# Fillers ahead of matmul steps by streamed rows, gates in two steps and a new step order in a fused four-layer kernel

**Trace summary.** How to read it: one execution, slowest core, us unless ns; L and a number is a source line. 1 busy time by engine, 2 the same in 40 slices (tenths; PEclk the granted TensorE clock), 3 DMA queues, 4 the chain that set the end, 5 groups by cost and what they waited for, 6 DMA issues and landing times.

```text
span 334.2 us, 8659 instructions; the slowest of 8 cores (326.1 to 334.2 us)
## 1 busy us (share of the span) xinstructions
PE 318.0 (95%) x3514; PEld 276.7 (83%) x3514; DVE 193.7 (58%) x764; ACT 154.8 (46%) x342; POOL 59.4 (18%) x72
## 2 busy tenths in 40 slices
PE   2999999999999999999999999999999999999994
PEld 2598578479878889899988888789988878999994
DVE  2553243379158997988858783834555393543621
ACT  3323433362442643704335674581626626943830
POOL 3202029240070200012003100303202020020000
PEclk9975996795559999999999968999996997999998
DMA  5878142251000000000338100000000000000000
GB/s 96 191 189 227 27 108 80 55 162 48 0 2 2 3 2 0 4 2 2 101 108 253 34 2 0 3 2 2 3 2 0 3 0 2 3 2 0 20 2 18
DMA packets 10252, 14.69 MB, mean 44 GB/s; under 512 B 2490, under 2 KB 6546, under 8 KB 10084
## 3 DMA queue, kind: packets, MB, share of 16 engines
q1 hardware_dynamic: 10212, 14.14, 16.0%
HBM read 13.82 MB, written 0.31 MB: 42 GB/s over the span
## 4 chain that ended last, share of the span: by engine, by line
PE 70%; issue 13%; DVE 10%; ACT 2%; POOL 2%; DMA 1%; SPq 1%; POOLq 0%; DVEq 0%
PE p_S L1783 19%; PE p_B L1769 7%; PE p_B L1920 5%; PE p_B L1775 4%; DVE s_MX L1445 4%; PE p_B L2034 3%; PE p_B L1875 3%; PE p_B L1783 3%; PE p_S L1866 3%; PE p_B L1791 2%; PE p_B L1850 2%; PE p_B L1793 2%; PE p_B L2073 2%; PE p_S L1838 1%; PE p_B L1884 1%
## 5 line engine op out<-in xcount | busy, mean ns | idle before, releaser
L1783 PE MATMUL p_S<-s_eye 128*128 128x128 bf16 x1247 | 89.7, 234 | 6.9 <-DMA s_eye<-in_eye 6.6
L1783 PEld LDWEIGHTS p_S<-s_eye 128*128 128x128 bf16 x1247 | 81.9, 106 | 11.5 <-DMA s_eye<-in_eye 6.6
L1445 DVE TENSOR_REDUCE s_MX<-p_S 128x4 f32<-128x512 f32 x48 | 30.9, 683 | 2.6 <-PE p_S L1838 2.5
L1197 ACT ACTIVATE s_H<-p_B,s_pC 128x256 f32<-128x256 f32 (+1 forms) x47 | 21.4, 477 | 23.0 <-PE p_B L1769 22.9
L1012 POOL TENSOR_TENSOR s_s<-s_s,s_half 128x32 f32<-128x32 f32 x4 | 22.1, 5537 | 47.8 <-DVE s_s L1413 47.8
L1920 PE MATMUL p_B<-s_pC,s_H 128*128 128x144 f32 (+1 forms) x220 | 29.0, 288 | 0.0
L1147 ACT ACTIVATE s_Pm<-p_S 128x1024 f32<-128x1024 f32 x24 | 24.4, 1025 | 7.8 <-PE p_S L1866 7.8
L1920 PEld LDWEIGHTS p_B<-s_pC,s_H 128*128 128x128 f32 (+1 forms) x220 | 27.6, 190 | 0.2 <-ACT s_H L1197 0.2
L1775 PE MATMUL p_B<-s_eye,s_QK 128*128 128x128 f32 x144 | 24.2, 311 | 0.1
L1016 POOL TENSOR_TENSOR s_X<-s_X,s_GA 128x144 f32<-128x144 f32 x12 | 5.9, 490 | 86.5 <-DVE s_GA L1474 86.5
L1690 DVE SCALAR_TENSOR_TENSOR s_pC<-s_pC 128x240 f32<-128x240 f32 (+14 forms) x60 | 19.7, 328 | 2.1
(11 more groups left out here) (305 smaller groups left out, 643.9 us busy)
## 6 DMA issues: line engine op xcount, KB each, us to landing
s_pC<-in_rotw SPq DMA_DIRECT2D x8, 256.0 KB, 4.1
s_SG<-in_main SPq DMA_DIRECT2D x6, 288.5 KB, 3.4
s_GATE<-gates SPq DMA_DIRECT2D x3, 576.0 KB, 5.4
s_pC<-in_pack SPq DMA_DIRECT2D x1, 1450.0 KB, 7.2
s_SGS<-in_mains SPq DMA_DIRECT2D x6, 180.3 KB, 4.1
s_pC<-in_mod SPq DMA_DIRECT2D x2, 432.0 KB, 6.3
s_pC<-in_pack SPq DMA_DIRECT2D x2, 362.5 KB, 7.3
s_pC<-in_rott SPq DMA_DIRECT2D x8, 64.0 KB, 4.1
```

Source lines behind the costliest of these rows:

```text
L1197: e.activation(hb[0:n, to, :], bank["up", i][0:n, 0:128 * G], ACT.Gelu_apprx_tanh, bias=b1[l][0:n, 5 * x + to:5 * x + to + 1]).then_inc(SE ...
L1445: e.tensor_reduce(MX[n % 2][:, 4 * q:4 * q + 4], bank["s1", (n, q // 2)][:, 512 * (q % 2):512 * (q % 2) + 512].rearrange("p (h k) -> p h k ...
L1783: e.matmul(bk[:, 0:128], warm, warm, start=True, stop=True)
```

**Timings so far.**

| | before |
|---|---|
| time, median of 3 | 334.11 us (332.6 to 336.64) |
| profiled execution | 336.0 us; span of its slowest core 334.2 us, the eight cores 326.1 to 334.2 us |
| mean granted TensorE clock | 0.900 on the slowest core, 0.899 to 0.921 on the eight |
| TensorE (PE) busy | 318.0 us, 95% of the span, 3514 matmuls |
| of that, fillers (L1783) | 105.28 us |
| VectorE (DVE) busy | 193.7 us, 58% |
| ScalarE (ACT) busy | 154.8 us, 46% |
| GpSimd (POOL) busy | 59.4 us, 18% |
| chain that ended last | PE 70%, issue 13%, DVE 10%, ACT 2%, POOL 2%, DMA 1%, SyncE's queue 1% |

**Reference program.**

```python
# layer 0 (and, without g_q/g_k norms, layer 2)
mod = silu(c) @ w_mod + b_mod            # shifts, scales and gates, 6 x 144
xn = ln(x) * (1 + sc_msa) + sh_msa
q, k, v = heads(xn @ w_qkv + b_qkv)      # 16 heads of 9
attn = softmax(einsum('bhqd,bhkd->bhqk', ln(q, g_q), ln(k, g_k)) * 9 ** -0.5)
x = x + g_msa * (merge(attn @ v) @ w_proj + b_proj)
x = x + g_mlp * (gelu((ln(x) * (1 + sc_mlp) + sh_mlp) @ w1 + b1) @ w2 + b2)
# layer 1
U, _ = qr(P)                             # P: 144 x 64
R = expm(skew(silu(c) @ W.T + b))        # one 64 x 64 rotation per batch element
z = x @ U
x = x + (z @ R - z) @ U.T
# layer 3: as layer 2, but the MLP is four experts, the two best weighted by a softmax
x = x + g_mlp * sum_e(gate_e * (gelu(xn @ w1[e] + b1[e]) @ w2[e] + b2[e]))
```

**Modification.**

- In `plan()`, the activity of TensorE in a window is no longer its busy time but the rows that its matmuls stream (`p.act`: columns, four times for float32, weighted by the rows of the operand over 128 and a quarter for tiles of 32 columns). Where the activity reckoned ahead of a step is too little, up to 12 fillers are put in front of it. Fillers are also no longer placed before the identity has been loaded.
- The cost of a transfer in `plan()` has a part for each of its rows.
- The store of the gates and their reload are two steps of SyncE ("mg" and "mh"). The modulations of layers 2 and 3 have staging rows in the buffers H, so that other steps of ScalarE wait for the stores.
- The first three pieces of weights stand side by side in one staging buffer, each with a semaphore of its own.
- The tiles of the iteration have 128 rows, of which 64 to 127 are zero, and a tail of 17 rows has 32.
- `order()` has other positions for most steps, with separate constants for each layer.

```diff
+def staged(j):
+
+    return (0, C * j) if j < 3 else (j % 2, 0)
...
+        p.act = n * (4 if y.dtype == F32 else 1) * k / 128 * (0.25 if m == 32 else 1)
...
+        p.act = 2 * x.shape[0] ** 2 / 128
...
+        run = 4 * (C if len(o.shape) == 3 and o.shape[-1] == C else cols(o))
+        p.size = 4 * int(np.prod(o.shape)) * (run + EACH) / run
...
-RATE = 170
+RATE, EACH = 250, 500
...
-RESERVED = {"dve": 300}
-
-
-
-WINDOW, SLOW_BELOW, FAST_ABOVE, SHARE = 3413.33, 0.6, 0.8, 0.75
-
-
-
-HUM = 55, -250
-HUMP = -400
+RESERVED = {"dve": 495}
+
+
+
+WINDOW, PHASE, ENOUGH = 3413.33, 1700.0, 2950
+
+
+
+HUM = 55, -227
+WARM, MORE, FORCE = 1.0, 1.104, 12
+HUMP = -112
...
-    events, count, now = [], 0, 0.0
-    work, slow, window = deque(), 2, WINDOW
+    events, count, now = [(500.0, -1, "sp", ("begun", 1))], 0, 0.0
+    work, slow, window = deque(), 2, PHASE
...
-            if e == "pe" and gap is None and (idle["S"] or idle["B"]):
+            if e == "pe" and gap is None and (idle["S"] or idle["B"]) and value.get(id(SEM["d_first"]), 0) >= 48:
                 gap = now, (idle["S"] or idle["B"])[-1]
             return
         if e == "pe":
-            if gap is not None and doing[e][1] == 0:
+            k0 = doing[e][1] == 0
+            if gap is not None and k0:
                 hums = int((now - gap[0] - (HUM[1] if heads["dve"]["lu"] else HUMP)) / HUM[0] / slow)
                 hummed = gap[0] + hums * HUM[0] * slow
-                work.append((gap[0], hummed))
+                if hums > 0:
+                    work.append((gap[0], hummed, 128.0 * hums))
                 for _ in range(hums):
                     use = "hum", (len(lists[e]),)
                     lists[e].insert(-1, use)
                     bank[use], before[use] = (gap[1],), {last[gap[1]]} if gap[1] in last else set()
                     tiling = 128, 128
             gap = None
+            if k0 and FORCE:
+                s = doing[e][0]
+                slowness()
+                d = sum(p.ns for p in parts[e][s]) * slow
+                lack = ENOUGH * WARM * MORE - sum(p.act for p in parts[e][s]) - active(max(now, hummed) - max(0, WINDOW - d), max(now, hummed))
+                hums = min(FORCE, int(lack / 128) + 1) if lack > 0 and value.get(id(SEM["d_first"]), 0) >= 48 else 0
+                free = idle["S"] or idle["B"]
+                if hums > 0 and free:
+                    begun = max(now, hummed)
+                    hummed = begun + hums * HUM[0] * slow
+                    work.append((begun, hummed, 128.0 * hums))
+                    for _ in range(hums):
+                        use = "hum", (len(lists[e]),)
+                        lists[e].insert(-1, use)
+                        bank[use], before[use] = (free[-1],), {last[free[-1]]} if free[-1] in last else set()
+                        tiling = 128, 128
...
-            busy = p.ns * (SHARE if tiling[0] == 32 else 1)
             ns += max(0.0, hummed - now) / slow
-            work.append((now + (ns - busy) * slowness(), now + ns * slow))
+            slowness()
+            work.append((now + (ns - p.ns) * slow, now + ns * slow, p.act))
             ns *= slow
         events.append((now + ns, count, e, None))
         ends[e] = now + ns
         count += 1
 
+    def active(lo, hi):
+
+        return sum(act * (min(b, hi) - max(a, lo)) / (b - a) for a, b, act in work if b > lo and a < hi)
+
     def slowness():
 
         nonlocal slow, window
         while window <= now:
-            busy = sum(max(0.0, min(b, window) - max(a, window - WINDOW)) for a, b in work) / WINDOW
-            if busy < SLOW_BELOW:
-                slow = 2
-            elif busy > FAST_ABOVE:
-                slow = 1
-            while work and work[0][1] <= window:
+            slow = 1 if active(window - WINDOW, window) >= ENOUGH else 2
+            while work and work[0][1] <= window - WINDOW:
                 work.popleft()
             window += WINDOW
...
-ROT = -3.0
-E1 = -16.0
-W2 = 20.0
-W3 = 112.0
-SQ = -60.0
+ROT = -1.612
+GATES = -11.0
+E1 = -13.01
+W2 = 31.082
+W3 = 129.326
+SQ = -59.13
 LU = -1.0
-LATE = 110.0
-AGE = 0
-BASE3 = 150.0
-PAIR = 2
-MLP2 = 6
-MLP3 = 6
-MOE = 6
-TWIN = 1
-START = {"switch": 0.477, "lend": -0.24}
+LATE = 108.16
+AGE = 17
+BASE0 = -19.387
+BASE3 = 125.817
+STEP0 = 0.096
+STEP2 = 0.05
+STEP3 = 0.034
+PAIR0 = 1.177
+TWIN0 = 0.167
+MLP0 = 6
+MOD2 = -11.0
+MOD3 = -10.0
+RX0 = 0.0
+PAIR = 2.704
+MLP2 = 1.578
+MLP3 = 4.859
+MOE = 7.811
+TWIN = 1.279
+START = {"switch": 0.477, "lend": -0.372}
...
-        s = {0: -30.0, 2: -11.0, 3: -10.0}[l]
+        s = {0: -30.0, 2: MOD2, 3: MOD3}[l]
...
-        put(s + 0.4, "mg", l)
+        put(s + 0.4 if l else GATES, "mg", l)
+        put(s + 0.45 if l else GATES + 0.1, "mh", l)
...
-    base = {0: -20.0, 2: 100.0, 3: BASE3}
+    base = {0: BASE0, 2: 100.0, 3: BASE3}
...
-            p = base[l] + (PAIR if l else 2) * (n % B // 2) + n % 2 * (TWIN if l else 1) + 0.5 + 0.05 * k
+            p = base[l] + (PAIR if l else PAIR0) * (n % B // 2) + n % 2 * (TWIN if l else TWIN0) + 0.5 + {0: STEP0, 2: STEP2, 3: STEP3}[l] * k
...
-        p = base[l] + {0: 6, 2: MLP2, 3: MLP3}[l] + {0: 2, 2: PAIR, 3: MOE}[l] * (m % NG)
+        p = base[l] + {0: MLP0, 2: MLP2, 3: MLP3}[l] + {0: PAIR0, 2: PAIR, 3: MOE}[l] * (m % NG)
...
-        NQ, GN, TN = sb("NQ", [64, 4 * D + C]), sb("GN", [64, D]), sb("TN", [64, D])
-        NW, QOT = NQ[:, 0:4 * D].rearrange("p (k j) -> p k j", k=4), NQ[:, 4 * D:]
+        NQ, GN, TN = sb("NQ", [128, 4 * D + C]), sb("GN", [128, D]), sb("TN", [128, D])
+        NW, YT = NQ[:, 0:4 * D].rearrange("p (k j) -> p k j", k=4), NQ[:, 4 * D:]
+        QOT = YT[0:64, :]
         QO, PW = sb("QO", [72, 2, D]), sb("PW", [64, 2, D])
-        MN = [sb(f"MN{i}", [64, D]) for i in range(2)]
+        MN = [sb(f"MN{i}", [128, D]) for i in range(2)]
...
-        WM = [(Pm[0][:, 0:1024], Pm[0][0:17, 1024:2048]), (WE[0][:, :], WE[1][:, :])]
-        MR = [Pm[1][0:B, 1024 * i:1024 * i + 864] for i in range(2)]
-        MODS = {0: (WM[0], MR[0], MRS[0]), 2: (WM[1], MR[1], MRS[1]), 3: (WM[1], MR[1], MRS[1])}
+        WM = [(Pm[0][:, 0:1024], Pm[0][0:32, 1024:2048]), (WE[0][:, :], WE[1][:, :])]
+        MR = [Pm[1][0:B, 0:864]] + [H[i][0:B].rearrange("p a b -> p (a b)")[:, 0:864] for i in range(2)]
+        MODS = {0: (WM[0], MR[0], MRS[0]), 2: (WM[1], MR[1], MRS[1]), 3: (WM[1], MR[2], MRS[1])}
...
+        def sg_landed(j):
+
+            if j < 3:
+                return f"d_sg{j}", 32
+            return f"d_sg{3 * (j % 2)}", 32 * (j // 2)
...
                 elif stage == "mg":
                     l, k = i[0], LAY.index(i[0])
                     w.wait_ge(*at("mod_cp", k, 1))
                     e.dma_start(gsc[l], MODS[l][1][:, 0:864].rearrange("p (k c) -> p k c", c=C)[:, G_A:G_M + 1:G_M - G_A, :]).then_inc(
                         SEM[f"d_gs{l}"], 16)
+                elif stage == "mh":
+                    l = i[0]
                     w.wait_ge(f"d_gs{l}", 16)
                     e.dma_start(GATE[l][:], gsc[l].unsqueeze(0).to_broadcast([128, B, 2, C])).then_inc(SEM[f"d_gt{l}"], 16)
...
-                    k = j % NSG
-                    if j >= NSG:
+                    k, o = staged(j)
+                    if j > 3:
                         w.wait_ge(*at("wl", j - NSG))
                     lo = c0 + (432 if part == "f" else 0)
-                    e.dma_start(SG[:, k, 0:c], a[f"main{l}"][0:128, lo:lo + c]).then_inc(SEM[f"d_sg{k}"], 16)
-                    e.dma_start(SGS[0:80, k, 0:c], a[f"mains{l}"][:, lo:lo + c]).then_inc(SEM[f"d_sg{k}"], 16)
+                    landed = SEM[sg_landed(j)[0]]
+                    e.dma_start(SG[:, k, o:o + c], a[f"main{l}"][0:128, lo:lo + c]).then_inc(landed, 16)
+                    e.dma_start(SGS[0:80, k, o:o + c], a[f"mains{l}"][:, lo:lo + c]).then_inc(landed, 16)
                 elif stage == "ed":
                     n = i[0]
...
-                    if l == 3:
-                        w.wait_ge("d_gs2", 16)
-                        w.wait_ge(*at("mod_t", 1))
-                        w.wait_ge(*at("mod_rs", 1))
...
-                        for l in LAY:
-                            w.wait_ge(f"d_gs{l}", 16)
-                        w.wait_ge(*at("mod_t", 2))
-                        w.wait_ge(*at("mod_rs", 2))
+                        w.wait_ge("d_gs0", 16)
+                        w.wait_ge(*at("mod_t", 0))
...
+                    if k < 2:
+                        w.wait_ge(f"d_gs{LAY[k + 1]}", 16)
+                        w.wait_ge(*at("mod_t", k + 1))
+                        w.wait_ge(*at("mod_rs", k + 1))
...
+                    for t in (NQ, GN, TN, *MN):
+                        e.memset(t[64:128, :], 0.0).then_inc(SEM["z_one"], 1)
...
-                    e.matmul(bk[0:64, 0:D], eye[0:64, 0:D], NW[:, 2, :], start=True, stop=False)
+                    e.matmul(bk[0:64, 0:D], eye[:, 0:D], NW[:, 2, :], start=True, stop=False)
...
```

(55 more changed lines are left out.)

6 lines of the change are left out of this document (3 added, 3 removed).

**Forecast.** TensorE was taken to set the time, stretched by its low granted clock and by fillers. Terms of -5, -1.5, -1, +2 (mostly hidden) and -1.5 us were summed to -7 us: 327 us, range 318 to 336 us.

**Outcome.** New time over old: 0.948, so faster.

The changed kernel took 318.6 us (median of 4 runs, 315.31 to 325.64), the kernel before beside it 335.38 us (332.6 to 336.81). The ratio is 0.948, 95% interval 0.936 to 0.959. Ratios leave out executions in which some of the cores ran disturbed; the medians take all.

A forecast was written before the change was run, and what follows sets the result against it.

The forecast's parts named there:

- 80:100 at a clock of 0.50: Window 80:100, PE busy throughout: at clock 1.00 its real matmuls take 9 us less, fillers give 3.8 back: -5 us.
- The count of fillers: In 80:100, some 60 more fillers at 63 ns were to give back 3.8 us of the gain.
- The low stretches at 20:30 and 50:60: Windows at clocks 0.57 and 0.61, some 5 us at stake; a third counted, as waits for loads start them: -1.5 us.
- Rows of zeros in the iteration: Iteration matmuls: rows taller than 64 cost nothing in streamed columns; no gain was counted for them.
- The gates in two steps and the staging: SyncE no longer waits through a landing, and the first three weight pieces no longer wait for one another: -1 us.
- forced fillers where the clock is high: Fillers forced where the clock already was 1.00: +2 us, mostly hidden in stretches where DVE is busy.
- new order, -1.5 us: The new order of attention and MLP steps was counted as a gain of 1.5 us.
- The other side: Clock still falls to 0.50 with 80 or more forced fillers ahead of real steps: 341 us; slower by over 1%: 0.14.

**Why the prediction was right in its direction and too small in its size.**

The main cause of the measured time, 318.6 us against 335.4 us, is TensorE's clock: the change holds it at 2.4 GHz where it had stood at 1.2 GHz, by filler matmuls ahead of steps and by zero rows that make the iteration's operands 128 rows tall. The changed kernel in its old step order took 320.46 us, and with just these two taken out of that 335.71 us (the kernel before beside it: 335.7 us). Averaged over all cores these two account for 13 of 20 us: 329.9 us before, 325.1 us with all but these two, 312.0 us with them, 310.2 us with the new order too (in the new order they are worth the same: 322.8 us without them). The first 5 us came at nearly the same low-clock time (59 and 57 us a core) and go to the gates, the staging and the new placing of fillers in idle gaps together. The cores' mean granted clocks of a profiled execution went from 0.899..0.921 to 0.939..0.981 with the change.

The prediction was 327 us, a gain of 7 us; the gain was 17 us (335.38 - 318.6).

- **TensorE's clock and fillers bound the kernel, and 80:100 at a clock of 0.50 is worth about 5 us.** The number fits, in part by luck. The part of the span with most of that stretch, from the first to the last step of the elimination on VectorE, shrank from 91.0 to 85.5 us (medians of the cores). But with the fillers ahead of steps and the 128 rows both left out it was already down to 87.1 us in the old order and 83.7 us in the new one; the low clock then lay ahead of it. The count of fillers was wrong on the way there. 60 more were expected in 80:100, and that window has 88 instead of 18; but in all, the fillers fell from 1460 to 1298, with 118 of them ahead of steps.
- **The low stretches at 20:30 and 50:60 give back a third of what is at stake, -1.5 us, as a low clock there begins in waits for loads.** This is the step that failed, together with the zero rows put at nothing. The time up to the first elimination step fell from 74.9 to 60.6 us, -14.3 us, with its low-clock time from 22.1 to 1.7 us. Most of it is due to the two clock holders: in the old order, zero rows and fillers ahead of steps alone took this time from 75.0 to 63.0 us. Waits for loads did not stand in the way: in the kernel before, TensorE was busy for 10.00 of 10 us in both windows, and on none of its cores did TensorE stand still for over 0.5 us between 7 and 100 us. The prediction also weighed only the real matmuls of those two windows. But an iteration of twelve rounds between TensorE and VectorE or ScalarE stands there, each round waits in TensorE's queue behind whatever else is in it, and what it loses reaches the end whole: on two cores of the changed kernel the first elimination step came at 59.4 and 69.1 us, and the cores ended the same 9.7 us apart, at 305.2 and 314.9 us. Of these, 7.7 us are one low stretch of 17.1 us and 2.0 us a late load ahead of it.
- **Rows of zeros in the iteration cost nothing in streamed columns.** True of the duration: its 64x64 matmul took 218 ns, its 128x64 one 222 ns (medians). The Trainium skill, "TensorE: Matmul & The Clock Gate", section "LDWEIGHTS (loading the stationary operand)", says that the contraction's rows do not matter for the time of a weight load; the trace agrees to 3 ns (135 ns with 64 rows, 138 ns with 128). But the prediction gave the rows no gain either, and that was wrong. With the iteration back on 64 rows, all else as changed, the kernel took 328.65 us and its first elimination step came at 70.3 us instead of 60.6. In the kernel before, 128 rows alone took 331.39 us, 0.986 of it (0.978 to 0.994).
- **The gates in two steps and the staging, -1 us; forced fillers where the clock is high, +2 us; new order, -1.5 us.** The first was too small if the mean of the cores is taken: the kernel with the old order and neither of the two clock holders takes a core 325.1 us instead of 329.9, -5 us, in which the new placing of fillers in idle gaps has a share that no run separates. The slowest core did not gain from it (335.71 us). The second can't be seen as a cost: without the 118 fillers ahead of steps the kernel took 325.77 us, 7 us more, so that on the whole they paid for themselves. The third fits by the mean (312.0 us in the old order, 310.2 in the new). On cores with no low clock ahead of the elimination its first step comes at 62.3 to 63.6 us in the old order and 59.3 to 59.5 in the new, so that the new order is worth some 3 us there; but more cores of the changed kernel then have a long low stretch later (0.50 at 249:266, 6.6 us), and the metric takes the slowest core (ratios of 0.947 and 0.948).
- **The other side, that the account of activity misses the chip's and the clock stays at 0.50: 341 us.** It did not happen: 80:100 stands at 1.00.

The account still misses the chip's now and then: seven of the eight profiled cores stand at 1.2 GHz for 10.2 us somewhere between 68 and 89 us, and six of the eight for 17.1 us or more at the start or around 255 us. At the start the record tells which cores fall. On four of them TensorE stood still for 1.2 to 2.5 us at a time between 9 and 16.2 us, and just these four then had a clock of 0.50, for 3.4, 17.1, 17.1 and 20.5 us; on the four others it did not stand still for over 0.5 us there, and the clock stayed at 1.00 up to 68 us. Behind these waits are loads: on cores 5 and 7 TensorE waited for one itself (2.5 and 1.6 us), on cores 2 and 3 by way of VectorE. The wait on core 5, 8 to 18 us:

```profile
PE p_B L1841 <- DMA s_Pm<-in_mod: 2.5, 1, 2.5
```

So for what low clock is left at the start, the prediction's reason holds. This is read from one execution; no run moved the loads. Why some cores fall around 250 us and others, in step with them to 0.1 us, do not, isn't settled.

**What to carry to other kernels.**

Read a low-clock stretch together with the chain that passes through it. Low-clock time in a serial chain of small steps between engines went to the end here at nearly half its length (7.7 us for 17.1), and the 2.0 us of a late load ahead of it arrived whole. A busy TensorE can still be a slow one: padding the 64-row operands with zero rows cost 4 ns in 218 here and held the clock, and the fillers ahead of steps paid for themselves. When a change has several parts, freeze the order of the instructions and take single parts out: order and clock hide each other otherwise. And where the metric is the slowest of eight cores, look at the mean of the cores too: it showed 5 us here that the slowest core did not.

**What the runs showed of the hardware that was not expected.**

- The clock stood at 1.2 GHz with TensorE busy without a gap: 20.00 of 20.00 us in 80:100 of the kernel before. The Trainium skill, "TensorE: Matmul & The Clock Gate", Part 1, "What's actually happening", has the gate follow how busy the engine has been, idle for 1.2 GHz and busy for 2.4 GHz. Taken as busy time that rule would have had 2.4 GHz there; the measurement decides. What moved the clock at equal busy time was rows: 64 more rows of zeros took the low clock ahead of the elimination from 26.2 to 1.7 us.
- The same program on eight cores of one chip in one execution ran with 11.6 to 38.7 us of low clock (2 x (1 - clock) x span), and the spans followed, 305.2 to 317.4 us. In the kernel before, it was 51.5 to 67.1 us and 326.1 to 334.2 us.
- The price of low clock was somewhat under half its length in three places: 7.7 us for 17.1 us at 16:34 (core 2; the other 2.0 us of its 9.7 are a late load), 6.6 us for 17.1 us at 249:266. In the elimination, which is VectorE's, core 5 had no low clock and took 80.6 us from first to last step, the other seven 10.2 us of it and 85.5 us: 4.9 us.
